# Attention of a graph network on TensorE: heads taken one by one, and heads taken in pairs

## The chip, the cores and the metric

The kernel runs on one core of a Trainium2 chip. The metric is the device time of one execution in microseconds (us), the median of several runs. Inputs and outputs lie in the chip's memory; everything between is kept on the core.

## What is computed

Four layers, each with a residual and a layer norm over 64 features, on 16 graphs of 512 nodes. `adj` is a sparse 512 x 512 matrix. The part that the change touches is the second layer, graph attention with 8 heads and an output layer of the same form:

```
def gat_layer(x, graph, W, b):
    h = x @ W
    s = jnp.einsum('bnd,bmd->bnm', h, h) * graph
    s = jnp.where(s == 0.0, NEG_INF, s)
    a = jax.nn.softmax(s, axis=2)
    return jnp.einsum('bnm,bmd->bnd', a, h) + b
...
heads = jax.vmap(lambda W, b: gat_layer(flow_x, graph, W, b))(Wh, bh)     # 8 heads, 64 -> 128
x = jax.nn.leaky_relu(cat, negative_slope=0.01)
out = gat_layer(x, graph, W_out, b_out)                                   # 1024 -> 64
return jax.nn.leaky_relu(out, negative_slope=0.01)
```

The other three layers (two products with `adj` each in layers one and three, one in layer four) stay as they are.

## The kernel before, in words

Since the scores are h h^T with h = x W, the kernel uses x (W W^T) x^T: for each head a left factor y = G x (`left_proj`, with G = W W^T), then 128 x 512 tiles of scores y^T x. A head of one graph is 4 such tiles, so the heads have 16 x 8 x 4 = 512 tiles, and the output layer 16 x 4 = 64 more. Values x are only 64 features wide, while TensorE's array has 128 rows; the kernel fills the other 64 rows with the low halves of an fp16 split: every fp32 operand is kept as a high fp16 and a low fp16 part, stacked in one operand of 128 rows (`YS`, `GS`, `UA`/`UB`). One product over 128 rows then gives high x high plus low x high, a second one adds high x low.

Each tile passes through all engines:

- `scores` (lines 990 to 992): three matmuls of 512 columns on TensorE, the mask and the two products.
- `scale_max` (738, VectorE): times the adjacency, with the row's maximum. `negate` (418, GpSimd), `exps` (541, ScalarE, with the row's sum), `recip` (751, VectorE), `norm` (423, GpSimd).
- `turn_probs` (1000, TensorE): four 128 x 128 fp32 transposes into one bank of PSUM.
- `probs_high` (549, ScalarE) and `probs_low` (756, VectorE): the turned tile is taken out of PSUM twice, as high fp16 and low fp16.

Per head there are besides: `left_proj` (1008, 1009) with its two evictions (555, 761); `times_values` (1024 over all 128 columns of the array, 1030 in two column groups of 64) with two evictions (562, 768) and a copy of half the rows by a DMA of SyncE (286); `head_out` (1041, 1042), taken out by `cat_small` and `cat` (569, 783); the split of the result (`cat_high` 575, `cat_low` 428); and `add_h2` (1049, 1050), which adds the head's share of the output layer. Once a graph, `columns` (974) turns x by TensorE.

There are five programs, one for each engine, in which every instruction stands in a fixed order. `attention` writes them: time is cut in slots of one tile, and the table `LAG` says for each operation how many slots behind the start of its tile (or of its head's first tile) it stands; the fraction orders operations within a slot. Engines meet at semaphores alone, and each engine takes its instructions strictly in this order. The heads of one graph are 32 slots, a loop body run once for each graph; the output layer has 8 slots for two graphs. PSUM has eight banks: two for scores, two for turned tiles, and one each for values (`bU`), `head_out` (`bO`), `add_h2` (`bH`) and the left factor (`bY`).

## Time and profile before

| | us |
|---|---|
| runs of the kernel before, median of 3 | 1359.51 (1359.29 to 1360.95) |
| the profiled execution | 1357.06 |
| its span on the core | 1355.2 |
| first layer and set-up, up to the first tile of scores | 104.6 |
| scores of the heads, 512 tiles | 951.5 |
| scores of the output layer, 64 tiles | 128.6 |
| from the last scores to the end of the attention | 16.5 |
| the rest (layers three and four) | 154.0 |

How to read it: the profile shows one execution. "Busy" is the time in which an engine has some instruction in flight; TensorE's instructions overlap, so what one of them costs in a dense stretch is the distance from its start to the next one's start (its pitch here), not its duration. PEld is TensorE's loading of the stationary operand, which runs beside its matmuls. The profiled execution is 2.5 us faster than the median of the runs.

### The profile page before, as it was taken

What the parts mean: (1) busy time and instruction counts of PE and PEld (TensorE: products, weight loads), DVE (VectorE), ACT (ScalarE), POOL (GpSimd) and SP (SyncE); (2) the same over time, 40 slices, a digit from 0 to 9 for tenths busy, and PEclk for the clock granted to TensorE, in tenths of its full rate; (3) what the DMA queues carried; (4) which work ended last, traced back from release to release, by engine and by line L of the source; (5) the groups of instructions that cost most, each with busy time, mean ns of one, the idle gap of its engine ahead of it and who ended that gap; (6) DMA issues with size and microseconds to landing.
All of it is one profiled execution on the core that took longest, in us unless ns stands there. A gap on an engine that the chain in (4) does not pass through costs nothing.

```text
span 1355.2 us, 27312 instructions
## 1 busy us (share of the span) xinstructions
PE 1286.7 (95%) x7397; PEld 730.6 (54%) x7544; DVE 1212.2 (89%) x3042; ACT 1113.2 (82%) x2490; POOL 768.9 (57%) x1440
## 2 busy tenths in 40 slices
PE   6988999999999999999999999999999999989985
PEld 6633555555555555555555555555555566647462
DVE  5177999999999999999999999999999998866566
ACT  4437999999999999999999999999999988842131
POOL 2053666666666666666666666666666554562326
PEclk9998999999999999999999999999999999999998
DMA  6000000000000000000000000000000000000002
GB/s 128 1 0 4 9 11 8 10 8 10 10 8 10 8 10 8 10 8 10 8 10 10 8 10 8 10 8 10 8 10 10 7 1 0 1 0 1 0 0 62
DMA packets 32245, 15.28 MB, mean 11 GB/s; under 512 B 22480, under 2 KB 31696, under 8 KB 32208
## 3 DMA queue, kind: packets, MB, share of 16 engines
q1 hardware_dynamic: 32208, 14.83, 4.9%
q8 instruction: 18, 0.29, 0.1%
q14 instruction: 19, 0.16, 0.0%
HBM read 4.33 MB, written 2.10 MB: 5 GB/s over the span
## 4 chain that ended last, share of the span: by engine, by line
PE 71%; DVE 12%; issue 6%; POOL 5%; ACT 4%; DMA 1%; DVEq 0%; POOLq 0%; ACTq 0%
PE PS L1000 16%; PE PS L991 8%; PE PS L1024 7%; PE PS L992 7%; PE PS L990 6%; PE PS L930 4%; PE PS L1030 4%; PE PS L911 3%; POOL arena L423 2%; DVE arena L756 2%; PE PS L1041 2%; PE PS L1049 2%; PE PS L1050 2%; PE PS L1008 2%; PE PS L1009 1%
## 5 line engine op out<-in xcount | busy, mean ns | idle before, releaser
L423 POOL TENSOR_SCALAR arena<-arena,rinv 128x512 f32<-128x512 f32 x576 | 398.6, 692 | 363.2 <-DVE rinv L751 361.5
L541 ACT ACTIVATE arena<-arena,negm 128x512 f32<-128x512 f32 x576 | 418.3, 726 | 0.0
L756 DVE TENSOR_TENSOR arena<-PS,arena 128x512 f16<-128x512 f32 x576 | 392.8, 682 | 18.2 <-ACT arena L549 15.2
L738 DVE CUSTOM_DVE_ANT_0 arena<-PS,ADJX 128x512 f32<-128x512 f32 x576 | 385.7, 670 | 3.6 <-PE PS L992 2.9
L549 ACT ACTIVATE arena<-PS 128x512 f16<-128x512 f32 x576 | 346.0, 601 | 35.3 <-PE PS L1000 30.2
L1000 PE MATMUL PS<-ident,arena 128*128 128x128 f32 x2304 | 355.0, 277 | 6.1 <-POOL arena L423 3.4
L1000 PEld LDWEIGHTS PS<-ident,arena 128*128 128x128 f32 x2304 | 267.9, 141 | 154.6 <-POOL arena L423 87.5
L991 PE MATMUL PS<-arena 128*128 (+1 forms) x576 | 219.5, 381 | 9.1 <-issue 4.9
L992 PE MATMUL PS<-arena 128*128 (+1 forms) x576 | 219.2, 381 | 0.0
L990 PE MATMUL PS<-MASK,identb 128*128 128x512 bf16 x465 | 178.4, 384 | 2.1 <-DVE arena L761 2.0
L1024 PE MATMUL PS<-arena 128*128 128x512 f16 x576 | 155.7, 379 | 0.7 <-DVE arena L756 0.7
L428 POOL TENSOR_TENSOR arena<-arena 128x512 f16<-128x512 f32 x128 | 148.7, 1162 | 10.2
L418 POOL TENSOR_TENSOR negm<-zero,mx 128x1 f32<-128x1 f32 x576 | 109.7, 190 | 49.2 <-DVE mx L738 15.0
L541 ACT ACTIVATION_READ_ACCUMULATOR arena<-arena,negm 128x1 f32 x576 | 117.2, 203 | 0.0
L783 DVE SCALAR_TENSOR_TENSOR arena<-PS,bhP,arena 128x512 f32<-128x512 f32 x128 | 96.1, 750 | 4.3 <-ACT arena L569 0.3
L930 PE MATMUL PS<-arena,ATh 128*128 128x512 f16 x320 | 95.2, 379 | 3.3 <-ACT arena L510 1.2
L761 DVE TENSOR_TENSOR arena<-PS,arena 64x512 f16<-64x512 f32 x128 | 88.9, 695 | 7.1 <-ACT arena L555 3.2
L992 PEld LDWEIGHTS PS<-arena 128*128 128x128 f16 x576 | 56.5, 98 | 67.6 <-issue 1.1
L751 DVE RECIPROCAL rinv<-rsum 128x1 f32<-128x1 f32 x576 | 87.1, 151 | 2.9 <-PE PS L992 1.3
L569 ACT ACTIVATE arena<-PS,bhS 128x512 f32<-128x512 f32 x128 | 87.9, 686 | 1.1 <-PE PS L1042 0.5
L990 PEld LDWEIGHTS PS<-MASK,identb 128*128 128x128 bf16 x576 | 56.1, 97 | 59.4 <-issue 52.8
L768 DVE TENSOR_TENSOR arena<-PS,arena 64x512 f16<-64x512 f32 x128 | 86.7, 678 | 0.0
(137 smaller groups left out, 1786.2 us busy)
## 6 DMA issues: line engine op xcount, KB each, us to landing
arena<-arena SPq DMA_DIRECT2D x128, 64.0 KB, 1.9
X<-in_x_dram SPq DMA_DIRECT2D x8, 256.0 KB, 5.2
out_dram<-X SPq DMA_DIRECT2D x3, 512.0 KB, 3.8
arena<-in_adj_dram SPq DMA_DIRECT2D x1, 1024.0 KB, 5.7
arena<-in_L_gnn_Wh_dram SPq DMA_DIRECT2D x2, 256.0 KB, 4.0
out_dram<-X SPq DMA_DIRECT2D x2, 256.0 KB, 2.6
arena<-in_L_gnn_W_out_dram SPq DMA_DIRECT2D x1, 256.0 KB, 3.9
arena<-in_L_gnn_weight_dram SPq DMA_DIRECT2D x2, 80.0 KB, 4.1
```

What stands on the lines that cost most here:

```text
L423: pool.tensor_scalar(PR[:, l % P_RING, :], PR[:, l % P_RING, :], rinv[:, r:r + 1], P_SCALE, ALU.mult, ALU.mult).then_inc(S["s_norm"], 1)
L428: pool.tensor_tensor(CL[:, u % 2, :], C32[:, u % 2, :], CH[:, u % 2, :], ALU.subtract).then_inc(S["c_lo"], 1)
L541: act.activation(PR[:, l % P_RING, :], TS[:, l % T_RING, :], ACT.Exp, bias=negm[:, r:r + 1], accum_out=rsum[:, r:r + 1]).then_inc(S["s_exp ...
L549: act.activation(PH[:, u % 2, :, P * i:P * i + P], blocks(2 + l % 2), ACT.Copy).then_inc(S["p_hi"], 1)
L738: dve.tensor_tensor_reduce(out=TS[:, l % T_RING, :], in0=bS[l % 2], in1=ADJX[:, l % NB, :], scale=1.0, scalar=-3.0e38, op0=ALU.mult, op1=A ...
L756: dve.tensor_tensor(PL[:, u % 2, :, P * i:P * i + P], blocks(2 + l % 2), PH[:, u % 2, :, P * i:P * i + P], ALU.subtract).then_inc(S["p_lo" ...
L930: last = pe.matmul(PS[:, c, :], left[:, j, bass.ds(P * i, P)], right[:, q, j, halfc(c)], start=(k == 0), stop=(k == 3 * NB - 1))
L990: pe.matmul(bS[l % 2], identb[:, :], MASK[:, i, :], start=True, stop=False)
L991: pe.matmul(bS[l % 2], YS[:, u % 2, P * i:P * i + P], hi, start=False, stop=False)
L992: pe.matmul(bS[l % 2], YS[:, u % 2, P * i:P * i + P], lo, start=False, stop=True)\
L1000: last = pe.transpose(blocks(2 + l % 2)[:, j, :], PR[:, l % P_RING, P * j:P * j + P], ident[:, :])
L1024: pe.matmul(bU, v, PH[:, u % 2, j, :], start=(j == 0), stop=False)
```

## The change

The heads are taken in pairs. A step is now one tile of each of two heads, a unit is the four steps of a pair of heads (or of a pair of graphs in the output layer), and there are 64 + 8 units. The array of TensorE is used in halves:

- Scores: the features of one head's left factor lie in rows 0 to 63, those of the other in rows 64 to 127. A matmul of 64 rows for the one and one of 64 rows for the other go to the two row groups of the array (`tile_position=(0, 0)` and `(64, 0)`) and into two banks. High and low are no longer stacked, so there are three products (high x high, low x high, high x low), and the mask is added in two of 64 rows each.
- Turning: the probabilities of both heads are turned in blocks of 64 rows x 128 columns, 16 transposes a step, alternately in the two row groups.
- Values: probabilities are kept in fp32 and not split. `times_values` is 8 fp32 matmuls with 64 columns of the array each, one head in each column group; `add_h2` is two fp32 matmuls of the same kind.
- The turned tile is taken out of PSUM once: one half by ScalarE (`probs_low`), one by VectorE (`probs_high`), both as fp32. `left_high`/`left_low` and `u_high`/`u_low` now serve two heads with one instruction each. `cat_high` and `cat_low` are gone, and so is SyncE's copy.
- The turned x is made once a graph by GpSimd (`double`, two instructions) and two transposing DMAs of SyncE (`turn_columns`), where ScalarE, TensorE and VectorE did it.
- PSUM: two pairs of banks (0 with 1, 5 with 6) are shared by scores and `head_out`, one bank for each half of a turned step, one for left factor, values and `rows`, one for `add_h2`.
- `LAG` counts steps of two tiles; the loop body is two graphs, and the output layer is written out.
- In the set-up, the mask is written by four VectorE instructions of 64 partitions (before: one of 128) that now stand behind the weights.

```diff
-    "scores": 11.0, "turn_probs": 17.8,
-    "left_proj": 9.3, "times_values": 22.9, "head_out": 25.5, "add_h2": 32.8,
+    "left": 2.2, "scores": 4.6, "turn": 8.3, "times_values": 12.85, "add_h2": 15.25,
+    "head_out": 14.1, "rows": 12.45,
...
+            def turn_columns(at, u):
+                if u % 4 == 0:
+                    g = u // 4 % 2
+                    b = at.graph(u)
+                    wait(sp, "s_ps", at.base + NB * u - 4 * NB)
+                    for k, (made, dst) in enumerate((("xdh", XH), ("xdl", XL))):
+                        wait(sp, made, b + 1)
+                        sp.dma_start_transpose(out=dst[:, g, :].rearrange("p (i n) -> p i n", i=NB),
+                                               in_=XD[:, k].rearrange("p i t f -> p (i t f)")).then_inc(S[XT_LANDED[g]], 16)
...
             def norm(at, l):
+                r = l % RING
                 wait(pool, "s_rec", at.base + l + 1)
...
+                for e in (0, 1):
+                    last = pool.tensor_scalar(E[:, r, e, :], E[:, r, e, :], rinv[:, r, e:e + 1], P_SCALE,
+                                              ALU.mult, ALU.mult)
+                last.then_inc(S["s_norm"], 1)
...
+            def probs_low(at, l):
                 u, i = l // NB, l % NB
                 wait_at_ends(act, "av_ps", at.ubase + u - 1)
-                wait(act, "t_ps", k + 1)
-                act.activation(PH[:, u % 2, :, P * i:P * i + P], blocks(2 + l % 2), ACT.Copy).then_inc(S["p_hi"], 1)
+                wait(act, "t_ps", at.base + l + 1)
+                act.activation(probs(u, i, 0), turned(0), ACT.Copy).then_inc(S["p_low"], 1)
...
+            for e in (0, 1):
+                for h in (0, 1):
+                    dve.tensor_scalar(MASK[HALF_ROWS[e], :, h, :], ADJ[HALF_ROWS[h]], 0.0, NEG * S_SCALE,
+                                      ALU.is_equal, ALU.mult).then_inc(S["masked"], 1)
...
+            def probs_high(at, l):
                 u, i = l // NB, l % NB
...
+                dve.tensor_copy(probs(u, i, 1), turned(1)).then_inc(S["p_high"], 1)
...
+            def left(at, u):
+                g = u // 4 % 2
+                wait(pe, "u_lo", at.ubase + u - AV_AHEAD)
+                if u % 4 == 0:
+                    wait(pe, XT_LANDED[g], 32 * (at.it + u // 8 + 1))
+                pe.matmul(bU, GH[0:F, u % 4, :], XH[0:F, g, :], start=True, stop=False, tile_position=(0, 0))
+                pe.matmul(bU, GL[0:F, u % 4, :], XH[0:F, g, :], start=False, stop=False, tile_position=(0, 0))
+                pe.matmul(bU, GH[0:F, u % 4, :], XL[0:F, g, :], start=False, stop=True, tile_position=(0, 0))\
+                    .then_inc(S["y_ps"], 1)
...
+            def scores(at, l):
+                u, i = l // NB, l % NB
+                block = slice(P * i, P * i + P)
+                if i == 0:
+                    wait(pe, "y_lo", at.ubase + u + 1)
+                bS = scores_of(l)
+                if (l - K) % NB == 0:
+                    wait(pe, "s_max", at.twice + 2 * l)
+                elif (l - K) % NB != 1:
+                    wait(pe, "s_max", at.twice + 2 * l - 2)
+                elif at.heads or (l - K) // NB < 0:
+                    wait(pe, "c_sb", at.ctwice + 2 * ((l - K) // NB) + 2)
+                else:
+                    wait(pe, "g2", (l - K) // NB + 1)
+                for h in (0, 1):
+                    for e in (0, 1):
+                        r = HALF_ROWS[e]
+                        pe.matmul(bS[e], IM[r, F - F * h:F - F * h + P], MASK[r, i, h, :], start=(h == 0), stop=False,
+                                  tile_position=(F * e, 0))
+                for way in range(3):
+                    for e in (0, 1):
+                        r = HALF_ROWS[e]
+                        left_part = YL if way == 1 else YH
+                        if at.heads:
+                            right = (XL if way == 2 else XH)[r, u // 4 % 2, :]
+                        else:
+                            right = (YL if way == 2 else YH)[r, u % 2, :]
+                        last = pe.matmul(bS[e], left_part[r, u % 2, block], right, start=False, stop=(way == 2),
+                                         tile_position=(F * e, 0))
+                last.then_inc(S["s_ps"], 1)
+
+            def turn(at, l):
+                k = at.base + l
+                r = l % RING
+                wait(pe, "p_low", k)
+                wait(pe, "p_high", k)
+                wait(pe, "s_norm", k + 1)
+                pe.nop(nofuse=True)
+                for e in (0, 1):
+                    for j in range(NB):
+                        for h in (0, 1):
+                            rows = HALF_ROWS[h]
+                            last = pe.transpose(turned(h)[:, j, e, :], E[rows, r, e, P * j:P * j + P], ident[rows, rows],
+                                                tile_position=(F * h, 0))
+                last.then_inc(S["t_ps"], 1)
+
+            def times_values(at, u):
...
+                for j in range(NB):
+                    for e in (0, 1):
+                        v = XF[:, u // 4 % 2, j, :] if at.heads else XV2[:, u % 2, e, j, :]
+                        last = pe.matmul(bU[HALF_ROWS[e]], v, PT[:, u % 2, e, j, :], start=(j == 0), stop=(j == NB - 1),
+                                         tile_position=(0, F * e))
+                last.then_inc(S["av_ps"], 1)
+
+            def head_out(at, u):
+                bO = product_of(u)
+                wait(pe, "s_max", capped(at.twice + 2 * (NB * u + K - 1), 2 * UNIT_STEPS))
+                wait(pe, "u_lo", at.ubase + u + 1)
+                for way in range(3):
+                    for e in (0, 1):
+                        r = HALF_ROWS[e]
+                        last = pe.matmul(bO[e], (WL if way == 1 else WH)[r, u % 4, :], (UL if way == 2 else UH)[r, u % 2, :],
+                                         start=(way == 0), stop=(way == 2), tile_position=(F * e, 0))
+                last.then_inc(S["o_ps"], 1)
+
+            def add_h2(at, u):
...
+                for e in (0, 1):
+                    last = pe.matmul(bH[HALF_ROWS[e]], WO[:, 2 * p + e, :], C32[:, u % 2, e, :], start=(p == 0), stop=(p == 3),
+                                     tile_position=(0, F * e))
+                last.then_inc(S["h2_ps"], 1)
```

How TensorE's program stands within the heads' loop before, from the slot of a head's first tile. L990 to L992 are the scores of a tile, L1000 its turning, L1024 and L1030 `times_values`, L1049 and L1050 `add_h2`.

```order
L990 MATMUL PS<-MASK,identb 128x512
L991 MATMUL PS<-arena 128x512
L992 MATMUL PS<-arena 128x512
L1000 MATMUL PS<-ident,arena 128x128 x4
L1024 MATMUL PS<-arena 128x512 x4
L1030 MATMUL PS<-arena 64x512 x4
L197 REGISTER_ALU x2
L990 MATMUL PS<-MASK,identb 128x512
L991 MATMUL PS<-arena 128x512
L992 MATMUL PS<-arena 128x512
L1000 MATMUL PS<-ident,arena 128x128 x4
```

And after, from the step of a unit's `times_values` (L1003), through the next step's turning (L988) and scores (L963 the mask, L973 the products), to `head_out` (L1014) and `left` (L932 to L934) in the step behind.

```order
L1003 MATMUL PS<-arena 64x512 [waits p_high,p_low,y_lo]
L1003 MATMUL PS<-arena 64x512 x7
L181 REGISTER_ALU [waits p_high,p_low]
L988 MATMUL PS<-ident,arena 128x64 [waits s_norm]
L988 MATMUL PS<-ident,arena 128x64 x15
L181 REGISTER_ALU
L963 MATMUL PS<-MASK,IM 128x512 [waits s_max]
L963 MATMUL PS<-MASK,IM 128x512 x3
L973 MATMUL PS<-arena 128x512 x6
```

```order
L1014 MATMUL PS<-arena,WH 128x512 [waits u_lo,s_max]
L1014 MATMUL PS<-arena,WH 128x512
L1014 MATMUL PS<-arena,WL 128x512 x2
L1014 MATMUL PS<-arena,WH 128x512 x2
L932 MATMUL PS<-arena,GH 128x512 [waits u_lo]
```

A turning has 16 instructions of half the width where two tiles before had 8, scores have 10 where two tiles had 6, and a turning now waits for both evictions of the turning before it. Between `times_values` and the `head_out` that needs it stand one turning and one step of scores.

VectorE's program before, one tile and a bit more of the loop: L738 is `scale_max` with its read-out, L756 `probs_low`, L751 `recip`, L761 `left_low`, L783 `cat`.

```order
L756 TENSOR_TENSOR arena<-PS,arena 128x4x128
L197 REGISTER_ALU
L751 RECIPROCAL rinv<-rsum 128x1
L738 ISA arena,mx<-PS,ADJX 128x512
L738 ISA mx 128x1
L197 REGISTER_ALU
L761 TENSOR_TENSOR arena<-PS,arena 64x512
L783 SCALAR_TENSOR_TENSOR arena<-PS,bhP,arena 128x512
L756 TENSOR_TENSOR arena<-PS,arena 128x4x128
```

After, one step and the begin of the next: L723 is `scale_max`, once for each head, L740 `probs_high`, L734 `recip` for both heads, L745 `u_low`.

```order
L723 ISA arena,mx<-PS,ADJX 128x512
L723 ISA mx 128x1
L723 ISA arena,mx<-PS,ADJX 128x512
L723 ISA mx 128x1
L745 TENSOR_TENSOR arena<-PS,arena 128x512 [waits u_hi]
L740 COPY arena<-PS 128x4x2x64 [waits t_ps]
L181 REGISTER_ALU [waits s_exp]
L734 RECIPROCAL rinv<-rsum 128x2 [waits s_ps]
```

For two tiles VectorE took two L738, two L756 and two L751; it now takes two L723, one L740 and one L734.

## Rows read from the trace of the kernel before

**Rows 1.** Busy time by stretch: start:end, length, each engine, granted clock, DMA.
```profile
104.60:1056.10 951.50, 935.53 (x5293) 506.90 (x5388) 932.41 (x2444) 914.18 (x2075) 601.47 (x1172) 1.00 0.04 9
1056.10:1184.70 128.60, 126.61 (x818) 81.50 (x832) 116.45 (x329) 110.60 (x257) 67.65 (x141) 1.00 0.01 3
```

**Rows 2.** Timeline of TensorE's matmuls in the heads' loop.
```profile
601.50 0.38 PE L992 MATMUL PS<-arena 128*128 x1
601.72 0.60 PE L1000 MATMUL PS<-ident,arena 128*128 128x128 f32 x4
602.16 0.38 PE L990 MATMUL PS<-MASK,identb 128*128 128x512 bf16 x1
...
606.70 1.03 PE L1024 MATMUL PS<-arena 128*128 128x512 f16 x4
607.66 0.62 PE L1030 MATMUL PS<-arena 128*64 128x512 f16 x4
608.22 0.39 PE L990 MATMUL PS<-MASK,identb 128*128 128x512 bf16 x1
```

**Rows 3.** Timeline of the weight loads of line 1030, up to 607.67 and to 608.5.
```profile
607.66 0.11 PEld L1030 LDWEIGHTS PS<-arena 128*64 128x64 f16 x2 [0.42 <-issue]
...
607.66 0.14 PEld L1030 LDWEIGHTS PS<-arena 128*64 128x64 f16 x4 [0.42 <-issue]
```

**Rows 4.** Groups of instructions by form: count, busy us, mean ns, idle before.
```profile
L1000 PEld LDWEIGHTS PS<-ident,arena 128*128 128x128 f32 x2304 | 267.9, 141 | 154.6 <-POOL arena L423 87.5 <-issue 14.1 <-DVE arena L756 1.3
L911 PEld LDWEIGHTS PS<-BD,arena 128*128 128x128 f32 x448 | 52.3, 192 | 5.6 <-ACT arena L469 2.8 <-issue 2.7
```

**Rows 5.** Timeline of TensorE's fp32 matmuls, of 64 columns and of 128.
```profile
1134.09 0.22 PE L1077 MATMUL PS<-IIs,arena 128*128 128x64 f32 x1
...
1222.28 2.84 PE L911 MATMUL PS<-BD,arena 128*128 128x128 f32 x24
1224.96 0.60 PE L898 MATMUL PS<-ident,X 128*128 128x128 f32 x4
```

**Rows 6.** Timeline of VectorE, then of ScalarE, in the heads' loop.
```profile
604.50 0.69 DVE L756 TENSOR_TENSOR arena<-PS,arena 128x512 f16<-128x512 f32 x1
605.11 0.15 DVE L751 RECIPROCAL rinv<-rsum 128x1 f32<-128x1 f32 x1
605.18 0.67 DVE L738 CUSTOM_DVE_ANT_0 arena<-PS,ADJX 128x512 f32<-128x512 f32 x1
605.78 0.08 DVE L738 DVE_READ_ACCUMULATOR2_ANT mx<- 128x1 f32 x1
...
604.37 0.71 ACT L541 ACTIVATE arena<-arena,negm 128x512 f32<-128x512 f32 x1
...
605.07 0.58 ACT L555 ACTIVATE arena<-PS 128x512 f16<-128x512 f32 x1
605.55 0.69 ACT L569 ACTIVATE arena<-PS,bhS 128x512 f32<-128x512 f32 x1
606.12 0.60 ACT L549 ACTIVATE arena<-PS 128x512 f16<-128x512 f32 x1
```

**Rows 7.** Groups by form: an fp32 copy out of PSUM, and GpSimd's `norm`.
```profile
L662 DVE COPY arena<-PS 128x512 f32<-128x512 f32 x8 | 5.5, 689 | 7.0 <-PE PS L911 7.0
L423 POOL TENSOR_SCALAR arena<-arena,rinv 128x512 f32<-128x512 f32 x576 | 398.6, 692 | 363.2 <-DVE rinv L751 361.5
```

**Rows 8.** The page, its last part: DMA issues, KB each, us to landing.
```profile
arena<-arena SPq DMA_DIRECT2D x128, 64.0 KB, 1.9
arena<-in_adj_dram SPq DMA_DIRECT2D x1, 1024.0 KB, 5.7
```

**Rows 9.** Timeline of the start: VectorE's mask; the last row of x; the first left factor.
```profile
6.46 1.23 DVE L632 TENSOR_SCALAR MASK<-arena 128x2048 bf16<-128x2048 f32 x1 [6.46 <-DMA arena<-in_adj_dram]
...
97.20 0.69 DVE L706 TENSOR_TENSOR X<-arena 128x512 f32<-128x512 f32 x1
...
102.17 0.61 PE L1008 MATMUL PS<-arena,GS 128*128 128x512 f16 x1 [1.42 <-DVE arena L730]
```

More of the change, by code:

```diff
@@ L28 @@
 Q_SCALE = 2.0 ** -4
-ARENA = 40192
+ARENA = 37568
 SEMAPHORES = """
@@ new lines, in add_h2, with rows @@
+                last.then_inc(S["h2_ps"], 1)
+            def rows(at, u):
+                wait(pe, "y_lo", capped(at.ubase + u + before("rows", "left") + 1, UNITS))
+                for e in (0, 1):
+                    for i in range(NB):
+                        dst = bU.rearrange("p (e j f) -> p e j f", e=2, j=NB)[:, e, i, :]
+                        pe.matmul(dst, H2h[:, 2 * u + e, P * i:P * i + P], IE[:, F:P], start=True, stop=False)
+                        last = pe.matmul(dst, H2l[:, 2 * u + e, P * i:P * i + P], IE[:, F:P], start=False, stop=True)
@@ L1083, in _ @@
                        (head_out, "head_out"), (add_h2, "add_h2")],
-                      [(sum_h2, "sum_h2"), (sum_h2_rows, "sum_h2_rows"), (times_values, "out_values"),
-                       (rows_out, "rows_out")])
+                      [(sum_h2, "left"), (rows, "rows"), (times_values, "times_values"),
+                       (rows_out, "head_out")])
             keep_clock(68)
```

567 lines of the change are left out of this document (224 added, 343 removed), and 3 rows, old and new, of the table LAG.

## The prediction, made before the changed kernel ran

> **What bounds the kernel now.** I read the busy time by stretch first. In the 951.5 us of the heads' scores TensorE is busy 98%, VectorE 98%, ScalarE 96% and GpSimd 63% [rows 1]. Three engines are full at once, so the reader is to see that relief for one or two of them brings nothing alone: the new pace is set by the one that is left slowest. 512 tiles in 951.5 us are 14.87 us for the eight tiles of two heads, which is what one unit does after the change; the output layer takes 128.6 us for eight such units, 16.1 us each [rows 1].
>
> The timeline of TensorE comes next, since durations overlap and only pitches add up. The step from a 512-column fp16 matmul to the next instruction is 0.22 us (601.50 to 601.72), a turned tile of four blocks 0.44 us, `times_values` with both its mode changes 1.52 us (606.70 to 608.22) [rows 2]. Two heads: 24 score matmuls 5.2, 8 turned tiles 3.5, two `times_values` 3.0, 12 matmuls of line 1008, 1041 and 1049 kind 2.6, a quarter of `columns` 0.1. That is 14.4 of 14.87 us: TensorE is the bound by its own work, and waits are 0.4 us.
>
> VectorE and ScalarE by pitches [rows 6]: eviction 0.61, `recip` 0.07, `scale_max` 0.60 (605.18 to 605.78); exp 0.70 (604.37 to 605.07), copy 0.48, `cat_small` 0.57. They too sum to about 14 us for two heads.
>
> **TensorE after, part by part, for one unit.** What decides is how halves of the array run beside each other.
>
> *Do groups overlap?* In column groups they do: the four matmuls of line 1030 take 0.56 us (607.66 to 608.22), mode change included, where four unpaired ones would take 0.88 [rows 2], and two of their weight loads are shown inside the same 0.11 us, all four in 0.14 [rows 3]. So of a load shown as 0.11 us only about 0.03 keeps the next one of its group waiting. For row groups there is no row. Bounds: full overlap (a pair costs one) or none (a pair costs two). I take full overlap, by the nearest row, line 1030.
>
> *Scores:* 10 matmuls a step in 5 pairs, 5 x 0.216 = 1.08, four steps 4.32. Before 5.2.
>
> *Turning:* 16 blocks a step, 64 columns moved each. Before, a block of 128 moved columns has a pitch of 0.11 [rows 2]. What sets it, the load or the move? Eight pairs: 0.45 a step, 1.8 a unit. Bounds: 0.028 us a block (full overlap) to 0.11 (the row's pitch, no gain from fewer columns or from pairs), so 1.8 to 7.0 us a unit. I take 0.028, since both halves of it rest on rows; before 3.5.
>
> The Trainium skill ("TensorE: Matmul & The Clock Gate", § Back-to-back issue gap) gives about 81 ns as the sustained pitch of a weight load with a matmul of 128 columns. By that the turning would cost 1.3 us a step.
>
> *Values:* an fp32 matmul is two records (448 for line 911's 224 calls), each of 0.112 for 128 columns [rows 4, 5], so 0.43 to 0.45 for 512; if 0.112 were the load's price and the move one cycle a column, 0.216. I take 0.43 by the two cycles above. Passes start in program order, so the second pass of one head can pair with the first of the other, but the very first and the last stand alone: 8 matmuls are 16 passes in 9 places, 3.87, plus 0.2 for two mode changes. For these: line 1030's first matmul starts 0.1 late behind 1024's fourth (606.70 + 4 x 0.216 = 607.56, shown 607.66), and leaving costs the same. 4.06 in all; 3.44 + 0.2 if all pair. Before 3.0. The skill ("FP8 and Floating Point Precision", § TensorE Precision Notes) has true fp32 as four passes; the trace shows two records of double length, which comes to the same price.
>
> *`add_h2`:* 4 passes in 3 places 1.29, plus 0.2. Before 0.86. *`head_out`:* 3 pairs 0.65, before 0.86. *`left`:* 3 matmuls in one row group, unpaired, 0.65, before 0.86. `columns` goes.
>
> Sum: 4.32 + 1.80 + 4.06 + 1.49 + 0.65 + 0.65 = 12.97 us of work.
>
> **The other engines, one unit.** VectorE: 8 x 0.60, 4 x 0.61 (an fp32 copy out of PSUM is shown at 689 ns, as the split's subtraction [rows 6, 7]), 4 x 0.07, two evictions 1.2, two `cat` 1.4, a quarter of `keep_low` 0.15: 10.3. ScalarE: 8 x 0.70, 4 x 0.48, two evictions 1.0, two `cat_small` 1.1, 0.1: 9.8. GpSimd: 8 x 0.69 [rows 7], four small ones 0.8, a quarter of `double` and `values` 0.6: 6.9. All have room, so their removed splits are worth nothing beyond letting TensorE set the pace.
>
> **Waits that take the place of work.** Each turning waits for both evictions of the last one: 0.16 tail, 0.6 copy, some 0.1 of signals, 0.9 in all. One step of scores (1.08) stands between and covers it; were scores a place later, 0.9 x 4 a unit would show. `head_out` waits for `u_low`: from the end of `times_values` 0.2 + 0.5 + 0.1 + 0.6 + 0.1 = 1.5, covered by a turning and scores (0.45 + 1.08), just. Behind it the step's scores wait for the maxima of the step before, whose scores end 1.53 after `times_values`. VectorE then does `u_low` (to 1.45), `probs_high` (2.05), two `scale_max` (3.3), signal 3.4; TensorE has done `head_out`, `left` and the turning at 3.3. Then `add_h2` waits for `cat`, which waits for ScalarE's `exps` and `cat_small`: 4.74, and scores end at 4.5, so 0.3. Together about 0.5 a unit: 13.5 us.
>
> The transposing DMAs are in no row. One DMA of 64 KB on this queue lands in 1.9 us, one of 1 MB in 5.7 [rows 8]; two in a row 3.8 to 11.4. From `double` (slot 0) to `left` (slot 2) TensorE has 7.8 us of work, GpSimd's two instructions take 2 of them: 5.8 are left. I take 3.8, hidden; each us beyond 5.8 costs 16 us in the kernel, up to 90.
>
> **Output layer.** A unit: four matmuls 0.86, scores 4.32, turning 1.8, `rows` 16 small ones 0.9 to 1.9, `times_values` 4.06, `rows_out` 0.9: 13.3, with waits 13.7, before 16.1.
>
> **Start and end.** The mask: one VectorE instruction of 1.23 [rows 9] becomes four, some 3.4 more ahead of the first splits of layer one, of which the weights' earlier readiness and slack hide half: +1.5. First left factor: x is ready at 97.9 [rows 9], `double` 2.0, DMAs 3.8, so 103.7 for 102.2, and one matmul more: +2. The last unit drains with two tiles a step and a 4 us `times_values`: +3.
>
> **Sum.** Heads 64 x (13.5 - 14.87) = -88. Output 8 x (13.7 - 16.1) = -19. Start and end +6.5. 1357.1 - 100.5 = 1256.6 for an execution like the profiled one; the median lies 2.4 above it: **1259 us**.
>
> **The rivals.**
>
> *Turned blocks at 0.055 us* (row groups' loads or moves one after another, or issue at that pace). For it: no row shows two row groups. Against: line 1030's loads. Price 0.9 x 4 = 3.5 us a unit for 1.8: work 14.8, waits hidden by it, 14.9; output 15.2. 64 x 0.03 - 8 x 0.9 + 6.5 = +1: 1360, no change.
>
> *Turned blocks at 0.11 us, each as in the row.* The place is `turn`, 2304 pairs of blocks. 7.0 us a unit: 18.2 us, output 18.5. 64 x 3.33 + 8 x 2.4 + 6.5 = +239: 1598, slower. It decides from 0.056 us a block on; half-way between the two, at 0.08, the time is about 1470 (64 x 1.65 + 8 x 0.6 + 6.5 = +117). The Trainium skill's figure of the page named above (81 ns) would be that half-way case.
>
> *Row groups do not overlap at all, scores too.* 4.32 + 1.8 + 0.65 more: 19.7 a unit, output 20: 1359 + 309 + 31 + 6 = 1705. Then the change does not do what it says. Only the column groups' rows speak against it.
>
> *fp32 passes pair fully, or 512 columns cost less.* All pairs: 0.86 less, of which waits give back some: 1215. At 0.216 a pass: work 10.4, and VectorE's 10.3 with waits of 1.5 bounds: 11.8, 1359 - 196 - 19 + 6 = 1150.
>
> *Late DMAs or more waits than my count*, 0.5 to 1.5 us a unit: 1290 to 1340.
>
> **How the numbers follow.** Forecast (1225 to 1290) 0.50; waits or late DMAs (1290 to 1345) 0.13; full pairing 0.08; cheap fp32 0.03; 0.055 a block 0.13 (half of it faster, the rest split between no change and slower); 0.08 to 0.11 a block 0.09; no overlap 0.04. A difference under 0.2% can't be told here. Faster 0.80, same 0.03, slower 0.17. The range leaves out the cases above 0.07 a block and the cheap fp32: 1200 to 1370.
>
> **What would show it.** Right: a turning of 16 blocks in 0.45 us, a step of scores in 1.08 with matmuls starting in twos, 3.9 between `times_values` and the next turning, VectorE near 75% busy, a unit every 13.5 us. Wrong: turned blocks 0.055 or more apart, scores starting one by one, a wait of `left` for a DMA once a graph, or turnings that wait for VectorE's copy.

## The result, and the profile after

The changed kernel takes 1228.87 us, median of four runs (1224.84 to 1231.31), against 1360.0 us for the kernel before in the same runs: a ratio of 0.903, with a 95% interval of 0.901 to 0.906. The forecast was 1259 us, faster, with a range of 1200 to 1370; direction and range held, and the gain was 131 us where 100.5 were forecast. The profiled execution took 1227.49 us, with a span of 1225.6; the comparison below is with the profiled one of before (1357.06, span 1355.2).

The page of the changed kernel: busy time, then some of its groups (busy us, mean ns | idle before, releaser), one DMA and the two queues that carry instructions (packets, MB, share):

```profile
PE 1138.8 (93%) x10900; PEld 573.1 (47%) x10936; DVE 904.5 (74%) x2269; ACT 820.2 (67%) x1874; POOL 592.3 (48%) x1035
...
q8 instruction: 100, 1.64, 0.5%
q14 instruction: 21, 0.17, 0.1%
...
L1003 PE MATMUL PS<-arena 128*64 128x512 f32 x1152 | 264.4, 601 | 1.6 <-issue 0.8
L988 PE MATMUL PS<-ident,arena 64*128 64x64 f32 x4608 | 233.2, 229 | 23.1 <-issue 15.3
...
L745 DVE TENSOR_TENSOR arena<-PS,arena 128x512 f16<-128x512 f32 x64 | 44.3, 692 | 160.8 <-ACT arena L560 160.8
...
arena<-arena SPq DMA_TRANSPOSE x32, 2.3
```

TensorE is still the fullest engine. It now has 10,900 matmuls recorded for 7,397 (those of the attention are of half the array each, those of the other layers are as they were), and is busy some 148 us less than before (1286.7). VectorE has room, at 74%, but note where: 160.8 us of its idle time stand before one line, 745 (`u_low`), 64 times, 2.5 us a unit. That row turns out to matter more than the 74%.

The changed kernel by stretches (start:end, length, busy time of each engine, clock, DMA): the heads' scores, the output layer's scores, the tail of the attention.

```profile
107.00:944.40 837.40, 807.34 (x8413) 377.22 (x8413) 660.52 (x1792) 656.57 (x1537) 433.19 (x806) 1.00 0.04 6
944.40:1051.70 107.30, 103.06 (x1141) 51.34 (x1139) 81.28 (x216) 76.64 (x185) 57.97 (x100) 1.00 0.01 2
1051.70:1072.50 20.80, 16.51 (x160) 9.24 (x159) 9.98 (x21) 7.77 (x17) 9.22 (x12) 1.00 0.01 2
```

Against [rows 1] the heads went from 951.5 to 837.4 us (-114), the output layer from 128.6 to 107.3 (-21), the tail from 16.5 to 20.8 (+4), the start from 104.6 to 107.0 (+2.4). So nearly all of it lies where it was expected.

One unit on TensorE, from its timeline; it answers to [rows 2]:

```profile
586.69 3.65 PE L1003 MATMUL PS<-arena 128*64 128x512 f32 x16
590.28 0.71 PE L988 MATMUL PS<-ident,arena 64*128 64x64 f32 x16
590.82 0.59 PE L963 MATMUL PS<-MASK,IM 64*128 64x512 bf16 x4
591.25 0.81 PE L973 MATMUL PS<-arena 64*128 64x512 f16 x6
591.90 0.38 PE L1014 MATMUL PS<-arena,WH 64*128 64x512 f16 x2
...
592.55 0.38 PE L932 MATMUL PS<-arena,GH 64*128 64x512 f16 x1
592.76 0.38 PE L933 MATMUL PS<-arena,GL 64*128 64x512 f16 x1
592.82 0.33 PE L988 MATMUL PS<-ident,arena 64*128 64x64 f32 x2
...
593.65 0.63 PE L963 MATMUL PS<-MASK,IM 64*128 64x512 bf16 x4
594.09 0.84 PE L973 MATMUL PS<-arena 64*128 64x512 f16 x6
595.11 1.08 PE L1024 MATMUL PS<-arena,WO 128*64 128x512 f32 x4 [0.18 <-DVE arena L752]
596.12 0.71 PE L988 MATMUL PS<-ident,arena 64*128 64x64 f32 x16
596.67 0.59 PE L963 MATMUL PS<-MASK,IM 64*128 64x512 bf16 x4
597.10 0.81 PE L973 MATMUL PS<-arena 64*128 64x512 f16 x6
597.91 0.71 PE L988 MATMUL PS<-ident,arena 64*128 64x64 f32 x16
598.44 0.62 PE L963 MATMUL PS<-MASK,IM 64*128 64x512 bf16 x4
...
599.63 3.65 PE L1003 MATMUL PS<-arena 128*64 128x512 f32 x16
...
613.68 0.71 PE L988 MATMUL PS<-ident,arena 64*128 64x64 f32 x16 [2.83 <-issue]
```

`times_values` starts at 586.69 and again at 599.63: a unit is 12.94 us. By differences of starts: `times_values` 3.59 (16 passes in 8 places of 0.43, and 0.16 until a matmul that is not in column groups can start); a turning 0.54 (590.28 to 590.82); a step of scores 1.08 (590.82 to 591.90), five pairs at 0.216; `head_out` 0.65; `left` and the turning behind it together 1.10, for a turned block of the free row group starts inside `left`. Two places hold waits: `add_h2` starts 1.46 behind its scores' start, where 1.08 is work, some 0.12 the entry into column groups (as at the unit's end: 598.44 to 599.63 is 1.08 + 0.12) and 0.26 the wait for `cat` (line 752); and the turning at 597.91 stands 0.17 behind the end of the scores' pitch. The last row is of another kind: TensorE stands still for 2.83 us and waits for nothing that the profile shows. That happens six times, once at each jump back of the heads' loop, 15.3 us in all, the `issue` of line 988 above. The kernel before has no such gap.

Behind the last of the six (2.80 us) something more is seen, the granted clock in the column before the last two:

```profile
827.30:830.50 3.20, 3.20 (x10) 0.77 (x8) 1.37 (x5) 1.31 (x4) 1.95 (x4) 0.50 0.00 0
```

TensorE ran at half clock there (0.50, the level of 1.2 GHz), and the `times_values` of that unit took 4.90 us for 3.59. That costs some 1.6 us more; behind the other five jumps the clock stayed at 1.00.

### The profile page after: what moved, and what is told of

Its sections match the earlier page's. It is cut to its first block, busy times and chain, and to the rows that moved or that the text cites. A ratio compares the mean times of both kernels' runs of the same rounds, so it can differ in the third digit from the quotient of the medians.

```text
span 1225.6 us, 30884 instructions
## 1 busy us (share of the span) xinstructions
PE 1138.8 (93%) x10900; PEld 573.1 (47%) x10936; DVE 904.5 (74%) x2269; ACT 820.2 (67%) x1874; POOL 592.3 (48%) x1035
## 4 chain that ended last, share of the span: by engine, by line
PE 64%; DVE 13%; ACT 12%; issue 8%; POOL 3%; DMA 1%; DVEq 0%; SPq 0%; ACTq 0%; POOLq 0%
PE PS L1003 21%; PE PS L988 11%; PE PS L973 8%; ACT arena L547 7%; PE PS L963 6%; PE PS L1024 6%; PE PS L888 5%; DVE arena L752 5%; PE PS L869 4%; ACT arena L567 3%; DVE arena L723 1%; DVE arena L675 1%; PE PS L856 1%; POOL arena L393 1%; POOL arena L463 1%
## 5 line engine op out<-in xcount | busy, mean ns | idle before, releaser
L723 DVE CUSTOM_DVE_ANT_0 arena<-PS,ADJX 128x512 f32<-128x512 f32 x576 | 370.4, 681 | 4.7 <-PE PS L973 2.8
L988 PEld LDWEIGHTS PS<-ident,arena 64*128 64x128 f32 x4608 | 186.8, 138 | 181.7 <-issue 170.5
L1003 PE MATMUL PS<-arena 128*64 128x512 f32 x1152 | 264.4, 601 | 1.6 <-issue 0.8
L988 PE MATMUL PS<-ident,arena 64*128 64x64 f32 x4608 | 233.2, 229 | 23.1 <-issue 15.3
L973 PE MATMUL PS<-arena 64*128 64x512 f16 x1728 | 237.9, 378 | 0.0
L740 DVE COPY arena<-PS 128x512 f32<-128x512 f32 x288 | 197.4, 686 | 25.1 <-PE PS L988 24.4
L555 ACT ACTIVATE arena<-PS 128x512 f32<-128x512 f32 x288 | 170.8, 593 | 47.2 <-PE PS L988 44.3
L963 PE MATMUL PS<-MASK,IM 64*128 64x512 bf16 x1152 | 176.2, 379 | 2.7 <-DVE arena L715 1.5
L745 DVE TENSOR_TENSOR arena<-PS,arena 128x512 f16<-128x512 f32 x64 | 44.3, 692 | 160.8 <-ACT arena L560 160.8
L1003 PEld LDWEIGHTS PS<-arena 128*64 128x64 f32 x1152 | 77.3, 137 | 155.6 <-issue 155.2
L973 PEld LDWEIGHTS PS<-arena 64*128 64x128 f16 x1728 | 93.7, 94 | 94.0 <-issue 1.7
L560 ACT ACTIVATE arena<-PS 128x512 f16<-128x512 f32 x64 | 38.3, 598 | 100.4 <-PE PS L1003 100.4
L1024 PE MATMUL PS<-arena,WO 128*64 128x512 f32 x256 | 69.1, 617 | 11.1 <-DVE arena L752 11.0
```

The source lines that it names most:

```text
L555: act.activation(probs(u, i, 0), turned(0), ACT.Copy).then_inc(S["p_low"], 1)
L723: dve.tensor_tensor_reduce(out=E[:, r, e, :], in0=scores_of(l)[e], in1=ADJX[:, l % NB, :], scale=1.0, scalar=-3.0e38, op0=ALU.mult, op1=AL ...
L740: dve.tensor_copy(probs(u, i, 1), turned(1)).then_inc(S["p_high"], 1)
L963: pe.matmul(bS[e], IM[r, F - F * h:F - F * h + P], MASK[r, i, h, :], start=(h == 0), stop=False, tile_position=(F * e, 0))
L973: last = pe.matmul(bS[e], left_part[r, u % 2, block], right, start=False, stop=(way == 2), tile_position=(F * e, 0))
L988: last = pe.transpose(turned(h)[:, j, e, :], E[rows, r, e, P * j:P * j + P], ident[rows, rows], tile_position=(F * h, 0))
```

## The experiments

The questions were: does the pairing of half arrays carry the gain, and how are pairs formed; which engine sets the pace of a unit; and what is the gap at the loop's end? All times are beside runs of the kernel before of 1360 to 1362 us. A unit is read as above, away from the jumps. That matters for small differences: in experiments 1 to 6 the clock fell to 0.50 behind two to five of the six jumps, where it fell behind one in the changed kernel's trace, at some 1.5 us each, so a time can differ by a few us where the units are equal.

**1. Blocks of the turning ordered by row group, not alternating** (e1).

```diff
-                for e in (0, 1):
-                    for j in range(NB):
-                        for h in (0, 1):
+                for h in (0, 1):
+                    for e in (0, 1):
+                        for j in range(NB):
                             rows = HALF_ROWS[h]
```

> Turning: the eight blocks of row group 0 stand ahead of the eight of row group 1, where they alternated. Theory A (TensorE starts matmuls in program order, so groups overlap only where neighbours in the program lie in different groups): a turning takes 16 pitches of 0.062 us, 1.0 us for 0.55, which over 288 turnings is +0.45 x 288 = +130 us, 1358. Theory B (each group has its own order, and what stands a few instructions behind is pulled ahead): a turning stays at 0.55 us and the time at 1228.

Measured: 1292.64 us, a unit of 13.80 (+0.86, 0.22 for each of four turnings). Its timeline shows that blocks of one group and matmuls of the other pass each other:

```profile
603.03 0.79 PE L988 MATMUL PS<-ident,arena 64*128 64x64 f32 x13
603.61 0.39 PE L963 MATMUL PS<-MASK,IM 64*128 64x512 bf16 x1
603.66 0.35 PE L988 MATMUL PS<-ident,arena 64*128 64x64 f32 x3
603.84 0.39 PE L963 MATMUL PS<-MASK,IM 64*128 64x512 bf16 x2
```

The scores' first matmul, of the first row group, starts at 603.61, with three turned blocks of the other group, which stand ahead of it in the program, still to come (603.66). Neither forecast was right: not all of the pairing is lost, and not none.

**2. Scores ordered by head** (e2): five matmuls of the first head, then five of the second.

```diff
-                for h in (0, 1):
-                    for e in (0, 1):
-                        r = HALF_ROWS[e]
+                for e in (0, 1):
+                    r = HALF_ROWS[e]
+                    for h in (0, 1):
...
-                for way in range(3):
-                    for e in (0, 1):
-                        r = HALF_ROWS[e]
+                    for way in range(3):
```

> Scores: all five matmuls of one head ahead of the five of the other. Theory A (program order): no pairs, 2.16 us a step for 1.08, +1.08 x 288 = +311 us, 1540. Theory B (an order of its own for each group): 1.08 us a step, 1228.

Measured: 1254.34 us, a unit of 13.21 (+0.27). Neither forecast was right here either, but with five matmuls in a row for one group most of the pairing is kept. The masks (line 963) and the first product (971):

```profile
608.84 0.61 PE L963 MATMUL PS<-MASK,IM 64*128 64x512 bf16 x3
609.27 0.38 PE L971 MATMUL PS<-arena 64*128 64x512 f16 x1
```

Three mask matmuls start before the first product. The first head has only two, so the third is the second head's, which stands behind the first head's three products in the program.

**3. Values ordered by head** (e3): eight fp32 passes of the first head, then eight of the second.

```diff
-                for j in range(NB):
-                    for e in (0, 1):
+                for e in (0, 1):
+                    for j in range(NB):
```

> times_values: four fp32 matmuls (eight passes) of one head ahead of the other's, in column groups. Theory A: 16 passes of 0.43 us one after another but one pair in the middle, 6.5 us for 3.6, +2.9 x 72 = +210 us, 1440. Theory B: still 3.6 us, 1228.

Measured: 1352.96 us, a unit of 14.70 (+1.76), between the two forecasts. Two timelines, of matmuls that start between 606.51 and 608.27, and between 608.27 and 609.5:

```profile
606.52 1.93 PE L1003 MATMUL PS<-arena 128*64 128x512 f32 x4
...
607.86 1.94 PE L1003 MATMUL PS<-arena 128*64 128x512 f32 x7
```

The second answer takes in the fourth pass of the first, at 607.86. For the first 1.77 us only the first head's passes start, one every 0.43 us; from 608.29 on the two heads' passes start together, until the first head has none left. The second head's first pass (ninth in the program) starts beside the first head's fifth: three passes that wait for their own group are passed over, and not more. In experiment 1 it was also three blocks, and in experiment 2 the second head's first matmul (sixth in the program) starts beside the first head's second, again with three between. So TensorE does not start matmuls in program order across groups: each group keeps its own order, and a group that is free takes its next matmul if no more than three waiting ones stand ahead of it. (The description of the kernel before has each engine take its instructions strictly in order; for TensorE this holds within a group only.) The Trainium skill ("TensorE: Matmul & The Clock Gate", § The mechanism) says that matmuls start and end strictly in program order; these three traces disagree, and the measurement decides.

In the changed kernel's alternating order all pairs are full, and these three runs say what that order is worth: 0.86, 0.27 and 1.76 us a unit. The rival "row groups do not overlap" is dead, since scores cost 1.08 a step for ten matmuls.

**4. More work for VectorE** (e4): in every second step a copy of a turned tile more, 1.2 us a unit, into a buffer that nobody reads.

```diff
                 wait(dve, "t_ps", at.base + l + 1)
+                if i % 2:
+                    dve.tensor_copy(spare[:, l // 2 % 4], turned(1))
                 dve.tensor_copy(probs(u, i, 1), turned(1)).then_inc(S["p_high"], 1)
```

> VectorE copies each second half of a turning twice (the second copy goes to a buffer nobody reads): +0.6 us twice a unit, 10.3 to 11.5 us of VectorE's work. Theory: TensorE alone sets the pace of 12.94 us a unit, so the time rises by at most 0.1 us a unit, 1228 to 1236. Rival: VectorE is in the chain (add_h2 waits for cat), and most of 1.2 us a unit shows: +60 to +85 us.

Measured: 1301.44 us, a unit of 14.00 (+1.06). My theory fell: VectorE has 26% idle time, and still nearly every added nanosecond shows. TensorE's waits in the heads (us in total, times, longest), and VectorE's row from the page:

```profile
PE PS L991 <- DVE arena L743: 33.1, 55, 1.2
PE PS L966 <- DVE mx L724: 17.7, 62, 0.5
...
L748 DVE TENSOR_TENSOR arena<-PS,arena 128x512 f16<-128x512 f32 x64 | 44.3, 692 | 162.6 <-ACT arena L561 162.6
```

The idle time at `u_low` is 162.6 us, where it was 160.8: none of it took up the added work. VectorE waits hardly anywhere else in the heads, so its work and this wait fill its unit: 10.3 and 2.5 of 12.94 in the changed kernel, 11.5 and 2.5 of 14.00 here. Since the wait did not shrink, VectorE could not have gone much below 12.8 before either: it bounds the unit nearly as tightly as TensorE does.

**5. The same load, elsewhere** (e10): both copies in the step in which `times_values` runs.

```diff
+                if i == 0:
+                    dve.tensor_copy(spare[:, u % 2, 0], turned(1))
+                    dve.tensor_copy(spare[:, u % 2, 1], turned(1))
```

> The changed kernel with the same extra load on VectorE as in e4_more_vector (two copies more per unit, 1.2 us, into a buffer that nobody reads), but both are put into the step of times_values, the first of a unit, in which VectorE idles 2.5 us per unit in the changed kernel (160.8 us over 64 units at L745). Theory: VectorE's slack lies in the burst of times_values and nowhere else; the extra work falls into it and costs nothing, 0 to +0.2 us per unit, so 1228 to 1240 us. Rival: VectorE has no usable slack at all and each extra instruction shows wherever it stands, +1.0 us per unit as in e4, some 1295 to 1305 us.

Measured: 1231.54 us, a unit of 12.93. The theory held: the same 1.2 us cost 1.06 in one place and nothing in the other (the 2.7 us by which the time is longer are less than what three more falls of the clock cost). The row of `u_low`:

```profile
L749 DVE TENSOR_TENSOR arena<-PS,arena 128x512 f16<-128x512 f32 x64 | 44.3, 692 | 91.2 <-ACT arena L561 91.2
```

Its idle time fell from 160.8 to 91.2 us, by most of the 77 us of added work. VectorE's slack is real, but lies in one stretch.

**6. `add_h2` put directly behind `times_values`** (e8), so that TensorE enters and leaves fp32 columns once a unit and not twice.

```diff
-    "left": 2.2, "scores": 4.6, "turn": 8.3, "times_values": 12.85, "add_h2": 15.25,
+    "left": 2.2, "scores": 4.6, "turn": 8.3, "times_values": 12.85, "add_h2": 16.84,
-    "cat_small": 14.5, "keep_high": 16.3, "rows_sb": 11.95,
+    "cat_small": 14.5, "keep_high": 17.3, "rows_sb": 11.95,
-    "cat": 14.2, "keep_low": 17.0, "take_out": 14.8, "leaky": 16.2,
+    "cat": 14.2, "keep_low": 18.0, "take_out": 14.8, "leaky": 16.2,
```

> add_h2 moved from LAG 15.25 to 16.84, right ahead of the next unit's times_values, with keep_high and keep_low behind it. Theory: one way into and out of column groups (0.25 to 0.4 us a unit) and the wait for cat (0.2) go: -0.4 to -0.6 us x 72 = -29 to -43, 1186 to 1200. Rival: the burst of fp32 work grows to 4.4 us, and the other engines run dry behind it, or banks: no change or slower.

Measured: 1294.89 us, median of four runs, 0.951 of before (0.950 to 0.953), so 5% slower than the changed kernel; a unit is 13.77. The theory fell and the rival held. TensorE, then VectorE:

```profile
606.64 0.71 PE L988 MATMUL PS<-ident,arena 64*128 64x64 f32 x16 [1.12 <-DVE arena L740]
...
601.61 0.69 DVE L745 TENSOR_TENSOR arena<-PS,arena 128x512 f16<-128x512 f32 x1 [3.50 <-ACT arena L560]
```

The stretch without tiles for VectorE grew to 3.5 us here, and two steps later a turning waits 1.12 us for VectorE's copy. VectorE's 10.3 us of work and this wait make 13.8, the unit that was measured. It is experiment 4 again, from the other side: what feeds VectorE must be spread.

**7. The kernel before without the split of the probabilities** (e5): the low half of the turned probabilities is left out (the high half takes its place in the matmuls), and VectorE and ScalarE share the remaining eviction. TensorE's work stays.

```diff
-                wait(act, "t_ps", k + 1)
-                act.activation(PH[:, u % 2, :, P * i:P * i + P], blocks(2 + l % 2), ACT.Copy).then_inc(S["p_hi"], 1)
+                if i % 2 == 0:
+                    wait(act, "t_ps", k + 1)
+                    act.activation(PH[:, u % 2, :, P * i:P * i + P], blocks(2 + l % 2), ACT.Copy).then_inc(S["p_hi"], 1)
...
-                wait(dve, "p_hi", at.base + l + 1)
-                dve.tensor_tensor(PL[:, u % 2, :, P * i:P * i + P], blocks(2 + l % 2),
-                                  PH[:, u % 2, :, P * i:P * i + P], ALU.subtract).then_inc(S["p_lo"], 1)
+                if i % 2:
+                    wait_at_ends(dve, "av_ps", at.ubase + u - 1)
+                    wait(dve, "t_ps", at.base + l + 1)
+                    dve.tensor_copy(PH[:, u % 2, :, P * i:P * i + P], blocks(2 + l % 2)).then_inc(S["p_lo"], 1)
```

> The kernel before, without probs_low: the matmuls of line 1030 take the high part again (so the low half of the probabilities is left out), and the one eviction of a turned tile is done by ScalarE for even tiles and by VectorE for odd ones. VectorE's work falls from about 14 to 11.6 us for two heads, ScalarE's from 14 to 12.1; TensorE's stays at 14.4. Theory (TensorE's own work bounds): at most the waits of 0.4 us go, 0 to -30 us, 1330 to 1360. Rival (the relief of VectorE and ScalarE is what the change gained by): 12.5 to 13 us, 1230 to 1270.

Measured: 1325.97 us. The heads' stretch of it:

```profile
104.00:1032.00 928.00, 923.43 (x5411) 523.42 (x5412) 796.14 (x2204) 811.64 (x1832) 606.63 (x1177) 1.00 0.04 9
```

TensorE is busy 99.5% and the pace is 14.5 us for eight tiles, the 14.4 us of work that the prediction added up for the kernel before. So relief of VectorE and ScalarE alone is worth 35 of the 132 us (23.5 of them in the heads), a little more than the 30 that were expected at most. More relief could bring no more with TensorE as full as this: the other 97 us need its shorter work.

**8. The heads' loop written out** (e6): the changed kernel without a jump back.

```diff
-            if isinstance(value, int):
+            if isinstance(value, int) and not inner[0]:
                 wait(eng, name, value)
...
+            inner[0] = True
-            for it in loop(eng, 1, B // 2):
+            for it in range(1, B // 2):
                 for s in range(STEPS):
                     slot(s, [(At("heads", it), tile_ops, head_ops, -far, far)])
+            inner[0] = False
```

The flag `inner` keeps `wait_at_ends` from writing waits that the loop did not have.

> The changed kernel with the heads' loop written out in all five programs. In the changed kernel TensorE stands still for 2.3 to 2.8 us at each turn of the loop, with no semaphore late. Theory (the jump back costs it the fetch of instructions): all six or seven gaps go, -14 to -18 us, 1213. Rival (something is late there once in two graphs, whatever the loop): the gaps stay, 1228.

Measured: 1199.69 us, median of four runs (1199.22 to 1201.13), 0.881 of before (0.880 to 0.883): 29 us faster than the changed kernel and the fastest version here. TensorE's waits in its heads show no `issue` row:

```profile
PE PS L1028 <- DVE arena L756: 12.0, 60, 0.3
PE PS L967 <- DVE arena L719: 1.5, 1, 1.5
PE PS L992 <- POOL arena L449: 0.9, 1, 0.9
```

Some 17 us are the gaps (15.3, and 1.6 of the half clock behind the last of them), the other 12 a unit of 12.73 on average for 12.94. The second part was not forecast. It lies at the unit's last turning: from the start of the six products before it to its own start it is 0.65 us here (608.93 to 609.58) and 0.81 in the loop (597.10 to 597.91), so the wait of 0.17 is gone. With the loop, waits compare with a register that must be counted up; written out they compare with constants. That these register instructions are the cause was not tried by itself.

**9. Both, 6 and 8** (e9).

> Both of the last two. They touch different places, so the gains add: -43 to -60 us, about 1177. If either theory falls, only the other's part shows.

Measured: 1257.11 us, median of four runs, 0.923 of before (0.922 to 0.925), a unit of 13.53, far from the 1177 expected. Each part does here about what it did alone: without gaps too, `add_h2` beside `times_values` loses 0.8 us a unit.

**10. The kernel before with a loop body of three graphs** (e11), to see whether the gap comes from the body's length.

```diff
-            for it in loop(eng, 1, B):
-                for s in range(HEAD_SLOTS):
-                    slot(s, [(At("heads", it), tile_ops, head_ops, -far, far)])
+            for turn in loop(eng, 0, (B - 1) // 3):
+                for k in range(3):
+                    for s in range(HEAD_SLOTS):
+                        slot(s, [(At("heads", 3 * turn + (k + 1)), tile_ops, head_ops, -far, far)])
```

> The kernel before, with the body of the heads' loop written out for three graphs instead of one, so that it jumps back 5 times instead of 15 and TensorE issues some 1060 matmuls per turn, as the changed kernel does. Theory: the gap of 2.3 to 2.8 us at TensorE at each turn of the changed kernel's loop comes from the length of the loop's body, whatever stands in it; then some 5 gaps of 2 to 2.8 us appear here, where the kernel before has none, and the time goes from 1360 to 1368 to 1374 us. Rival: length does not matter and the gap belongs to something that only the changed kernel does; no gaps, 1358 to 1362 us.

Measured: 1379.8 us, 19.0 slower than before. TensorE, VectorE and ScalarE at the first jump back:

```profile
323.38 0.61 PE L991 MATMUL PS<-MASK,identb 128*128 128x512 bf16 x1 [3.08 <-issue]
...
323.36 0.69 DVE L739 CUSTOM_DVE_ANT_0 arena<-PS,ADJX 128x512 f32<-128x512 f32 x1 [2.77 <-issue]
...
323.93 0.72 ACT L542 ACTIVATE arena<-arena,negm 128x512 f32<-128x512 f32 x1 [2.66 <-issue]
```

The theory held in kind: the gap can be made in the kernel before by length alone. Its count and size were off: five turns have four jumps back, and 19 us for four is 4.7 each, not 2 to 2.8. Part of that is TensorE's clock. Two stretches, behind the first jump and behind the third:

```profile
323.30:326.00 2.70, 2.62 (x8) 1.41 (x9) 2.56 (x7) 0.81 (x2) 0.69 (x2) 0.50 0.05 15
692.60:695.40 2.80, 2.80 (x16) 1.58 (x16) 2.80 (x8) 1.94 (x5) 0.88 (x2) 1.00 0.07 15
```

Behind the first, second and fourth jump, for which TensorE had stood still 3.1 to 3.5 us, its granted clock was 0.50 (1.2 GHz) and its matmuls of 512 columns started 0.42 us apart; behind the third, after 2.95 us, it was 1.00 and they started 0.22 apart. From one jump's first matmul to the next one's, three graphs, the trace has 184.8, 184.4 and 181.8 us, where the kernel before takes 178.4. So a jump alone costs about 3.4 us here, and where the clock falls behind it, up to 3 more. Why it falls behind some jumps and not behind others no run here shows.

**11. The same with two graphs** (e12).

```diff
+            for turn in loop(eng, 0, (B - 1) // 2):
+                for k in range(2):
+                    for s in range(HEAD_SLOTS):
+                        slot(s, [(At("heads", 2 * turn + (k + 1)), tile_ops, head_ops, -far, far)])
+            for it in loop(eng, B - 1, B):
+                for s in range(HEAD_SLOTS):
+                    slot(s, [(At("heads", it), tile_ops, head_ops, -far, far)])
```

> The kernel before, with the body of the heads' loop written out for two graphs instead of one (seven turns, and the last graph in a loop of its own with one turn). What is asked: is the cost of the long body a threshold or does it grow with the length? From the traces, instructions per turn (matmuls, weight loads and the sequencer's own) are 737 on TensorE, 209 on VectorE and 181 on ScalarE for one graph; the body of three graphs had 2218, 619 and 541 and lost 4.7 us at each of its four jumps back (18.8 us); the changed kernel has 2292, 295 and 240 and its TensorE alone stood still, some 2.5 us at each of six jumps. Theory (each engine holds a number of instructions, 2048 on TensorE and 512 on the others by the Trainium skill, 'Runtime: NRT & Kernel Launch', § Instruction fetch mechanics; a jump back within them is free): two graphs are 1474, 418 and 362, all below, so no gaps over 1 us at TensorE and 1359 to 1364 us. Rival (the cost grows with the length of the body, or any body longer than one graph has it): 1.5 to 3 us at each of six jumps, 1370 to 1380 us.

Measured: 1374.71 us, 14.0 slower. The time is the rival's, but the trace is of a third kind. At its first jump, TensorE, VectorE and ScalarE:

```profile
263.90 0.39 PE L994 MATMUL PS<-MASK,identb 128*128 128x512 bf16 x1 [1.47 <-DVE mx L742]
...
263.14 0.69 DVE L742 CUSTOM_DVE_ANT_0 arena<-PS,ADJX 128x512 f32<-128x512 f32 x1 [2.29 <-issue]
...
263.69 0.72 ACT L545 ACTIVATE arena<-arena,negm 128x512 f32<-128x512 f32 x1 [2.15 <-issue]
```

TensorE no longer stands still by itself: its gap, of 1.6 us at most, names VectorE's maxima (behind one of the six the clock fell all the same, to 0.50 from 508.0 to 511.2). The gap is VectorE's and ScalarE's own. So there is a threshold, but one for each engine. By the instructions that the traces record per turn: TensorE had no gap of its own at 737 and at 1474 and had one at 2218 and 2292; VectorE none at 209 and 295, one at 416 and at 619; ScalarE none at 181 and 240, one at 362 and 541. The two instruction queues of the page say the same (three graphs, then two):

```profile
q8 instruction: 68, 1.11, 0.3%
q14 instruction: 103, 0.84, 0.2%
```
```profile
q14 instruction: 89, 0.73, 0.2%
q8 instruction: 24, 0.39, 0.1%
```

The kernel before has 18 and 19 packets there. Two graphs raise q14 to 89 and leave q8 at 24; the changed kernel raises q8 to 100 and leaves q14 at 21: q8 goes with TensorE's gap, q14 with the others'. The reading that fits all five bodies (this is argued from gaps and packets, not tried apart): at a jump back over more code than an engine holds, code is brought in anew and the engine waits for it. Written out (experiment 8), q8 still has 86 packets, but there is no gap: code in a row comes ahead of its use. The Trainium skill ("Runtime: NRT & Kernel Launch", § Instruction fetch mechanics) says this of taken branches, and gives 2048 instructions for TensorE and 512 for the others. For TensorE the trace agrees. For VectorE and ScalarE the gap comes already at 416 and 362 recorded instructions; whether that count misses instructions, or less than 512 can be used, no run here settles.

## Why the prediction was right, and where it missed

- *TensorE bounds, VectorE and ScalarE nearly as full.* Right [rows 1]; experiment 7 confirms the 14.4 us of work. "Brings nothing alone" was too strong: relief elsewhere brought 35 us, of which 23.5 are the waits in the heads.
- *Row groups overlap fully* (taken by line 1030 alone, 0.04 against). Right: scores 1.08 a step as forecast.
- *Mode changes 0.2 in all.* A little low: 0.12 in and 0.16 out.
- *Work 12.97, waits 0.5.* Work is 12.5 (scores 4.32, turnings 2.07, values 3.71, `add_h2` 1.13, `head_out` 0.65, `left` 0.65), waits 0.43. The waits' size and one of their two places (`add_h2` for `cat`, 0.26 for 0.3) were right. A unit is 0.56 us shorter than the 13.5 forecast, 36 us in the heads; the first two units, in a pipeline not yet full, take 18.3 us and save 7.6 more.
- *The loop.* Not thought of at all. The change doubles the body (two graphs' worth of units with half-array instructions), and at this length each jump costs 2.5 us, with the clock once 1.6 more: 17 us given back. That is why the miss is 26 us in the heads (-114 for -88) and not 43. That the forecast came as near as 30 us is partly luck: a place too many in `times_values` and in `add_h2` and a cost of the loop that was not known of cancel in part.
- *"All have room".* Wrong as a statement, harmless for the sum. VectorE has 2.6 us a unit to spare by sum (10.3 of 12.94, as forecast), and experiment 4 shows that it has almost none outside the stretch of `times_values`. A rival with less work on TensorE, such as the cheap fp32 passes, should have counted the wait at `u_low` into VectorE's bound, which shrinks only as `times_values` does.
- *Transposing DMA.* No wait of `left` for it in the heads: it lands in 2.3 us, and two in a row fit into the 5.8 that the prediction counted. Only at the start does TensorE wait for it, and the first matmul of `left` stands at 104.06, forecast 103.7.
- *Output layer 13.7 a unit, -19.* Its steady unit is 13.77, -21. Start +2.4 for +3.5, tail +4.3 for +3.

## What to carry to other kernels

Before calling an engine free, find where in the period its idle time lies: a burst on one engine makes another wait, and its idle share cannot be spent elsewhere. Work for two halves of the array is best written alternating, group by group; in these runs a group came forward past three waiting matmuls, not more. When a change makes a loop's body longer, count each engine's instructions in a turn: past a certain number (here between 1474 and 2218 recorded ones on TensorE, 295 and 416 on VectorE, 240 and 362 on ScalarE) every jump back costs some microseconds, and more where TensorE's clock falls behind it. A body written out, or a shorter one, gives them back.

## What the hardware showed that was not expected

- A group that is free takes its next matmul past up to three waiting ones of the other group (experiments 1 to 3).
- A jump back of a long body stops the engine whose code is too long for 1.9 to 3.2 us, in the kernel before too once its body is lengthened (experiments 10 and 11).
- Behind some of these gaps, and not behind others of the same length, TensorE's granted clock was 0.50: once of six in the changed kernel, three times of four in experiment 10.
- A unit takes 12.94 us in the loop and 12.73 written out, beside the gaps (experiment 8; its cause was not isolated).
- A transposing DMA (128 x 512 in fp16, 128 KB) lands in 2.3 us, where a plain copy of 64 KB takes 1.9 [rows 8].
